# A dense block ahead of the sorted expert tiles, two routing steps at a chunk and a third activation buffer, in a graph-attention and mixture-of-experts kernel

### What is the reference?

```python
def layer(x, adj, in2, W, b, w1, b1, w2, b2, gate_w, gate_b, W1, B1, W2, B2):   # N=4096, D=128, H=256, E=8
    h = in2 @ W.T + b
    logits = (h @ w1 + b1)[:, None] + (h @ w2 + b2)[None, :]
    coefs = softmax(leaky_relu(logits, 0.01) + -1e9 * (1.0 - (adj > 0)), axis=-1)
    x = x + coefs @ layernorm(x)
    xf = layernorm(x)
    probs = softmax(xf @ gate_w + gate_b, axis=-1)
    top2_vals, top2_idx = top_k(probs, 2)
    cw = zeros((N, E)).at[arange(N)[:, None], top2_idx].add(top2_vals)
    for e in range(E):
        y = gelu(xf @ W1[e] + B1[e], approximate=False) @ W2[e] + B2[e]
        x = x + cw[:, e, None] * y
    return x
```

### What does the change do?

Eight dense steps (supertile 5) are placed before the sorted tiles; the other sixteen stay behind them. Both kinds go through one list, `ITEMS`, with the same two-deep PSUM alternation. Routing takes up to two of its steps at a chunk of supertile 6; the coefficients of supertile 5 form a routing group of their own, computed during supertile 7. The activation buffer `hd` of the dense steps has three entries rather than two, and GELU waits for the low half of the step three back. A row's share now travels in the row, so the eviction of a sorted tile multiplies by it and the later weighing on GpSimd is gone. The low and high parts of a tile's second product are added in PSUM rather than by the eviction. The split of `b2` is made by ScalarE and VectorE.

```diff
+    GR = 3
     HEAD = 5
-    GROUP = ((0, HEAD * TS), (HEAD * TS, NK))
+    GROUP = ((0, HEAD * TS), (HEAD * TS, HEAD * TS + TS), (HEAD * TS + TS, NK))
     NT = (2 * HEAD * ST + E * (TW - 1)) // TW
     STEPS_D = [(s, e) for s in range(HEAD, NS) for e in range(E)]
     ND = len(STEPS_D)
+    ITEMS = [("dense", j) for j in range(E)] + [("tile", t) for t in range(NT)] + [("dense", j) for j in range(E, ND)]
+    FIRST = E
...
-        hd = g_row[:, 0:2 * FC * ST].rearrange("p (r f t) -> p r f t", r=2, f=FC)
+        hd = g_row[:, 0:GR * FC * ST].rearrange("p (r f t) -> p r f t", r=GR, f=FC)
...
-        share = gr[:, 2496:2560].rearrange("p (v n) -> p v n", v=2)
+        share = rows[:, 0:HEAD * TS, D + 1:D + 3].rearrange("p n v -> p v n")
...
+            sp.wait_ge(b2_lo, 1)
+            sp.dma_start(b2hl[1:2], b2_low).then_inc(b2_split, 16)
...
+                if t == XR:
+                    store_dense(HEAD)
...
-            def split_b2():
-
-                pool.wait_ge(b2_in, 32)
...
-                pool.tensor_scalar(row_id[:, 0:n1], row_id[:, 0:n1], float(N), None, ALU.add).then_inc(ids_moved, 1)
+                pool.tensor_scalar(row_id[:, 0:n1], row_id[:, 0:n1], float(N), None, ALU.add)
+                pool.tensor_copy(share[:, 0], share[:, 1]).then_inc(ids_moved, 1)
...
-                for v in range(2):
-                    for i in range(TS):
-                        ins = pool.tensor_scalar(yin[:, s, v, i], yin[:, s, v, i], share[:, v, s * TS + i:s * TS + i + 1], None,
-                                                 ALU.mult)
-                ins.then_inc(weighed, 1)
-                pool.wait_ge(weighed, s + 1)
...
+                    if p == 0 and s > HEAD:
+                        route_exp(s - HEAD - 1)
...
+                        act.activation(b2hl[0:1], b2_raw, ACT.Copy, scale=W_SCALE).then_inc(b2_hi, 1)
...
                     act.wait_ge(dh_ready, FC * j + f + 1)
-                    need(act, dlow_done, j - 1)
-                    act.activation(hd[:, j % 2, f], bank[:, HD[j % 2][f], :], ACT.Gelu,
-                                   bias=b1T[:, FC * STEPS_D[j][1] + f:FC * STEPS_D[j][1] + f + 1],
-                                   scale=1.0 / (X_SCALE * W_SCALE)).then_inc(dgelu_done, 1)
+                    need(act, dlow_done, j + 1 - GR)
+                    act.activation(hd[:, j % GR, f], bank[:, HD[ITEMS.index(("dense", j)) % 2][f], :], ACT.Gelu,
+                                   bias=b1T[:, FC * e + f:FC * e + f + 1], scale=1.0 / (X_SCALE * W_SCALE)).then_inc(dgelu_done, 1)
 
             def high_dense(j):
                 act.wait_ge(dgelu_done, FC * (j + 1))
                 need(act, d2_done, j + 1 - HRD)
-                act.activation(hdh[:, j % HRD], hd[:, j % 2], ACT.Copy, scale=C_SCALE).then_inc(dhigh_done, 1)
...
+            for i, (kind, m) in enumerate(ITEMS):
+                if i + 1 < len(ITEMS) and ITEMS[i + 1] == ("tile", 0):
+                    act.wait_ge(expert_ready, 1)
+                if i + 1 < len(ITEMS) and ITEMS[i + 1][0] == "tile":
+                    copy_x(ITEMS[i + 1][1])
+                if kind == "tile":
+                    experts.append(act.value_load(expert[0:1, m:m + 1], min_val=0, max_val=E - 1))
+                    gelu(m)
+                else:
+                    gelu_dense(m)
+                if i > 0 and ITEMS[i - 1][0] == "dense":
+                    high_dense(ITEMS[i - 1][1])
...
+                    if s == HEAD + 1 and (4 <= k < 10 or k >= 13):
+                        next(routers[0], None)
...
+                    if s == 2 and k == 26:
+                        dve.wait_ge(b2_hi, 1)
+                        dve.wait_ge(wsplit, 2)
+                        dve.scalar_tensor_tensor(b2_low, b2_raw, W_SCALE, b2hl[0:1], ALU.mult, ALU.subtract).then_inc(b2_lo, 1)
+                    if s == HEAD + 1 and k == 0:
                         route_a(0)
-                    if s == HEAD + 1 and (6 <= k < 19 or k >= 23) or last:
+                    if s == HEAD + 1 and (3 <= k < 10 or k >= 13):
                         next(routers[0], None)
+                    if last and k == 0:
+                        route_a(1)
+                    if last and k >= 5:
+                        next(routers[1], None)
...
-                both = bank[:, YB[t % 2], :].rearrange("p (s v d) -> p s d v", s=TP, v=2)
...
-                dve.tensor_reduce(y_sb[:, t % YR], both, AX_X, ALU.add).then_inc(y_done, 1)
+                for i in range(TP):
+                    ins = dve.tensor_scalar(y_sb[:, t % YR, i], bank[:, YB[(FIRST + t) % 2], D * i:D * i + D],
+                                            xt[:, t % XR, i, D + 1:D + 2], None, ALU.mult)
+                ins.then_inc(y_done, 1)
...
+                if j % E == 0:
+                    dve.wait_ge(cw_ready, 1 if j == 0 else 2)
+                    dve.wait_ge(x2_kept, s + 1)
...
+            post_0(NS - 1)
+            for i, (kind, m) in enumerate(ITEMS):
+                if i == 1:
+                    post_a(NS - 1)
+                    post_sum(NS - 1)
+                    post_b(NS - 1, 0)
+                if i > 0 and ITEMS[i - 1][0] == "dense":
+                    low_dense(ITEMS[i - 1][1])
+                if i == 1:
+                    dve.wait_ge(post_step, (NS - 1) * POST + 1)
+                    post_b(NS - 1, 1)
+                if kind == "tile":
+                    high(m)
+                if i >= LAG:
+                    finish(ITEMS[i - LAG])
+                if kind == "tile":
+                    low(m)
+                if i == 3:
                     post_b(NS - 1, 2)
                     dve.wait_ge(post_step, (NS - 1) * POST + 2)
                     post_b(NS - 1, 3)
-                if t == STD + 2:
+                if i == 4:
                     post_c(NS - 1)
-                if t == LOGIT + 1:
+                if i == 8:
                     post_d(NS - 1)
-                if t == EXP:
-                    route_a(1)
-                if t > EXP:
-                    next(routers[1], None)
-            dve.wait_ge(cw_ready, 1)
-            dve.wait_ge(x2_kept, NS)
-            for j in range(ND):
-                if j > 0:
-                    low_dense(j - 1)
-                if j < LAG:
-                    evict(NT - LAG + j)
-                else:
-                    add_dense(j - LAG)
+                if i == CHOOSE:
+                    route_a(2)
+                if i > CHOOSE:
+                    next(routers[2], None)
             low_dense(ND - 1)
-            for j in range(ND - LAG, ND):
-                add_dense(j)
+            for item in ITEMS[-LAG:]:
+                finish(item)
...
-                    if s == HEAD + 1 and k == 20:
+                    if s == HEAD + 1 and k == 11:
...
+            def ffn1(i, t):
                 e = experts[t]
                 pe.wait_ge(xtT_ready, t + 1)
-                need(pe, gelu_done, t - 1)
+                if i >= 2:
+                    gelu_of(ITEMS[i - 2])
...
+                mm(dst.rearrange("p (s d) -> p s d", d=D), scale16[:],
+                   b2_[:, bass.ds(e * D, D)].unsqueeze(1).to_broadcast([2, TP, D]), start=True, stop=False)
                 for f in range(FC):
-                    w2 = w2_[:, bass.ds(e * (FC * 2 * D) + f * 2 * D, 2 * D)]
-                    w2h = w2_[:, bass.ds(e * (FC * 2 * D) + f * 2 * D, D)]
-                    for i in range(TP):
-                        mm(dst[:, i], hh[:, r, f, P * i:P * i + P], w2, start=(f == 0 and i == 0), stop=False)
-                        mm(dst[:, i, 0:D], hl[:, r, f, P * i:P * i + P], w2h, start=False, stop=False)
-                ins = mm(dst[:, :, 0:D], scale16[:], b2_[:, bass.ds(e * D, D)].unsqueeze(1).to_broadcast([2, TP, D]),
-                         start=False, stop=True)
+                    w2h, w2l = (w2_[:, bass.ds(e * (FC * 2 * D) + (2 * f + v) * D, D)] for v in range(2))
+                    for k in range(TP):
+                        y = dst[:, D * k:D * k + D]
+                        hh_, hl_ = (w[:, r, f, P * k:P * k + P] for w in (hh, hl))
+                        mm(y, hh_, w2h, start=False, stop=False)
+                        mm(y, hh_, w2l, start=False, stop=False)
+                        ins = mm(y, hl_, w2h, start=False, stop=(f == FC - 1 and k == TP - 1))
...
+            def second(i):
+                kind, m = ITEMS[i]
+                if kind == "tile":
+                    ffn2(i, m)
+                else:
+                    ffn2_dense(i, m)
+
+            for i, (kind, m) in enumerate(ITEMS):
+                if i + 1 < len(ITEMS) and ITEMS[i + 1][0] == "tile":
+                    t = ITEMS[i + 1][1]
+                    if t == 0:
+                        pe.wait_ge(expert_ready, 1)
+                    experts.append(pe.value_load(expert[0:1, t:t + 1], min_val=0, max_val=E - 1))
+                    turn_x(t)
+                if kind == "tile":
+                    ffn1(i, m)
+                else:
```

(111 more changed lines are left out.)

73 lines of the change are left out of this document (14 added, 59 removed).

### What does the profiler show before the change?

One profiled execution on the slowest core, in us unless ns is written; L12 is line 12 of the kernel. 1 busy time (PEld: TensorE's weight loads), 2 busy tenths in 40 slices (PEclk: granted clock), 3 DMA queues, 4 the chain that ended last, 5 costly groups with the idle time before them and its releaser, 6 DMA issues.

```text
span 512.0 us, 6657 instructions
## 1 busy us (share of the span) xinstructions
PE 424.5 (83%) x2198; PEld 227.1 (44%) x2198; DVE 375.0 (73%) x792; ACT 182.5 (36%) x315; POOL 229.0 (45%) x262
## 2 busy tenths in 40 slices
PE   3799999999899799999999998004698998888884
PEld 3682434345234244453444443003466764555553
DVE  0437679898999998989999995001677976566656
ACT  1529910123210210202212021003767765666562
POOL 8902302011029520121000577671476778759990
PEclk9999999999999999999999999555989999999999
DMA  6999999999719999398000011114133311181002
GB/s 190 182 106 105 105 106 216 160 152 92 73 12 102 193 173 105 29 84 81 1 1 0 1 48 48 48 53 143 33 94 92 98 58 37 37 225 37 28 22 63
DMA packets 45398, 43.96 MB, mean 86 GB/s; under 512 B 4419, under 2 KB 41555, under 8 KB 45109
## 3 DMA queue, kind: packets, MB, share of 16 engines
q0 software_dynamic: 20928, 25.13, 41.0%
q1 hardware_dynamic: 23684, 18.39, 13.0%
q10 hardware_dynamic: 752, 0.02, 0.1%
HBM read 81.86 MB, written 11.99 MB: 183 GB/s over the span
## 4 chain that ended last, share of the span: by engine, by line
DVE 33%; PE 31%; ACT 12%; POOL 9%; DMA 8%; issue 7%; ACTq 0%; SPq 0%; DVEq 0%; POOLq 0%
DVE c L999 15%; PE bank L1219 15%; POOL sorted_x L509 9%; DVE maskT L1072 6%; ACT maskT L710 4%; DMA x<-in_x 4%; DVE maskT L767 4%; ACT g_row L703 3%; PE bank L1135 3%; DMA share<-in_L_gnn_inlayer 3%; PE bank L1283 2%; PE bank L1254 2%; DVE xs L841 2%; ACT share L591 1%; PE bank L1267 1%
## 5 line engine op out<-in xcount | busy, mean ns | idle before, releaser
L1219 PE MATMUL bank<-c,Y 128*128 128x512 f32 x512 | 236.1, 604 | 14.1 <-DVE c L999 13.2
L999 DVE SCALAR_TENSOR_TENSOR c<-g_row,r_col,maskT 128x512 f32<-128x512 f32 x256 | 189.5, 781 | 13.3 <-PE bank L1219 10.7
L1219 PEld LDWEIGHTS bank<-c,Y 128*128 128x128 f32 x512 | 90.8, 189 | 142.9 <-DVE c L999 83.7
L523 POOL DMA_INDIRECT choice_y<-Y,mask x54 | 62.9, 1164 | 24.2 <-issue 14.9
L504 POOL TENSOR_TENSOR rows<-xn,rows 128x512 f16<-128x512 f32 x6 | 8.8, 1468 | 121.4 <-ACT rows L634 121.4
L509 POOL DMA_INDIRECT sorted_x<-rows,share x40 | 47.7, 1192 | 23.4 <-DVE share L970 11.6
L1072 DVE SCALAR_TENSOR_TENSOR maskT<-g_row,maskT 128x1024 f16<-128x1024 f32 x24 | 31.1, 1296 | 31.3 <-ACT maskT L710 31.3
L1254 PE MATMUL bank<-ident,mask 128*128 128x128 f16 x108 | 11.1, 228 | 38.8 <-DMA mask<-sorted_x 33.6
L703 ACT ACTIVATE g_row<-bank,b1T 128x512 f32<-128x512 f32 x48 | 30.5, 684 | 33.3 <-DVE maskT L1072 31.4
L437 POOL DMA_DIRECT2D mask<-in_adj x24 | 15.8, 665 | 57.8 <-DVE maskT L767 57.6
L767 DVE STREAM_TRANSPOSE maskT<-mask 128x1024 uint32<-128x1024 uint32 x32 | 39.5, 1236 | 0.0
(11 more groups left out here) (195 smaller groups left out, 687.1 us busy)
## 6 DMA issues: line engine op xcount, KB each, us to landing
mask<-in_adj POOLq DMA_DIRECT2D x24, 512.0 KB, 17.6
mask<-in_adj POOLq DMA_DIRECT2D x32, 128.0 KB, 26.2
mask<-sorted_x SPq DMA_DIRECT2D x27, 132.0 KB, 2.2
sorted_x<-share SPq DMA_DIRECT2D x2, 1584.0 KB, 11.3
maskT<-choice_y SPq DMA_DIRECT2D x10, 256.0 KB, 4.8
share<-in_L_gnn_inlayer SPq DMA_DIRECT2D x2, 1024.0 KB, 10.2
share<-in_x POOLq DMA_DIRECT2D x8, 256.0 KB, 12.4
out<-x SPq DMA_DIRECT2D x8, 256.0 KB, 2.3
```

Of the source, the lines that this page charges most:

```text
L523: pool.indirect_dma_start(out=choice_y, out_offset=bass.IndirectOffsetOnAxis(ap=xt_id[:, t % XR, i, D:D + 1].bitcast(U32), axis=0), in_=y_ ...
L999: dve.scalar_tensor_tensor(c[:, k % CR].rearrange("p (s i) -> p s i", i=32), g_row[:, s * ST:s * ST + ST].rearrange("p (s i) -> p s i", i= ...
L1219: mm(bank[:, par, :], Y[:, k], c[:, k % CR], start=(k == 0), stop=(k == NK - 1)).then_inc(c_used, 1)
```

### How fast was the old version?

| | before |
|---|---|
| median of 3 runs | 515.39 us (514.81 to 516.31) |
| the profiled execution | 514.22 us, span 512.0 us |
| TensorE matmul busy | 424.5 us, 83% |
| VectorE busy | 375.0 us, 73% |
| ScalarE busy | 182.5 us, 36% |
| GpSimd busy | 229.0 us, 45% |
| GpSimd writes rows to their slots (line 509) | from 286.80 us to 347.1 us |
| mean granted TensorE clock | 0.963 |

### What did the forecast say?

TensorE's 33.6 us wait for sorted rows and the 3.56 us dense loop bound the kernel; 28 us moved into the wait, about 10 off tiles, 7 off steps, 4 from earlier start: span 462 against 512.0; expected 465 us, between 455 and 480.

### Did it help?

Faster: a run takes 7.6% less time than it did.

| | before | after |
|---|---|---|
| median | 515.1 us (513.95 to 516.31, 4 runs) | 476.14 us (475.18 to 476.78, 4 runs) |
| ratio to before | | 0.9242, 95% interval 0.9215 to 0.9269 |
| span of the profiled execution | 512.0 us | 474.1 us |

What follows compares the result with a forecast made beforehand.

Steps and rivals of the forecast that it cites:

- the tile stage: Sorted tiles, about 70 us before: freed of the slow clock and most normalization work, they should take about 59 us, to 407.
- The main cause: After the last supertile TensorE waits 33.6 us for the sorted rows; eight dense steps moved there fill 28 us.
- The way to end slower: First dense block waits for its own routing, then the scatter's queue, before an unshortened sequence: 520 us, chance of slower 0.02.
- The third buffer entry: Dense steps after the tiles: the loop of about 3.56 us opens, sixteen steps go at 3.15 us, 7 us saved.
- Faster routing: Slots ready at chunk 16 instead of 30: scatter starts about 11 us earlier, rows ready near 340 us, no longer decisive.
- Weighing on GpSimd: GpSimd's weighing was said to be beside the path, its removal giving nothing by itself.
- The forecast sum: Whole kernel: tiles from 348 us to 407, sixteen dense steps to 457, about 5 us draining and storing: span 462 against 512.0.
- tiles begin: End of the first dense block: eight dense steps fill 28 us from 319 us on, so tiles start at 348.
- sixteen steps, draining, storing: After the tiles: sixteen dense steps at 3.15 us, 50 us, to 457, then about 5 us of draining and storing.
- the step that failed: First dense block: eight steps at about 3.3 us each, with the last supertile's normalization and table changes, fill 28 us.

### Experiments: what held the first block

**The normalization moved into the tile stage.** The lines on ScalarE; VectorE and TensorE get the same shift of eight items, and the transposes go to another PSUM bank:

```diff
-                if i == 2:
+                if i == 10:
                     post_std(NS - 1)
-                if i == 3:
+                if i == 11:
                     post_c(NS - 1)
...
-        CHOOSE = 12
+        CHOOSE = 18
```

> The changed kernel with the normalization, transposes and gate logits of the last supertile moved from the first dense block into the tile stage (items 2 to 8 become 10 to 16, the last routing group from item 12 to 18). Theory, that work with its table changes and cross-engine waits is why eight dense steps took about 38 us where 3.1 us each were possible: the block shortens by 8 to 10 us, the tiles pay 1 to 3 us: about 468 us. Rival one, it costs the same wherever it stands, since every engine has to do it: 476 us. Rival two, the rows, loaded from 342 us on, hold the tiles back: at least 472 us.

Measured: 482.64 us, ratio 0.9353 (0.9315 to 0.9391): slower than the changed kernel, so my theory's time was wrong by more than 14 us. TensorE's steps in the block, and the chain that ended last after them, of this kernel:

```profile
334.73 0.37 PE L1336 MATMUL bank<-b2hl,scale 2*128 2x512 f16 x1
337.86 0.37 PE L1336 MATMUL bank<-b2hl,scale 2*128 2x512 f16 x1
346.71 0.60 PE L1336 MATMUL bank<-b2hl,scale 2*128 2x512 f16 x1
```

```profile
337.01 4.43 DMA sorted_x<-rows,share
341.49 2.08 DMA mask<-sorted_x
343.61 0.61 PE bank L1266 x4
```

The block did run at 3.1 us a step, until the first tile's rows, not there before 343.6 us, stopped TensorE (rival two). The clock fell with it, 0.66 granted on average from 340 to 350 us. And from the block's last second product to the first one of the later dense steps passed 73.5 us (353.80 to 427.25), against 63.7 us (357.61 to 421.29) in the changed kernel: the tiles paid 10 us for the normalization. So the work is not free among the tiles; rival one, that it costs the same wherever it stands, is nearer the truth than the theory, but at 482.6 us it cost more there.

**The same work in the block, in another order.** On VectorE the reciprocal deviation goes ahead of item 3's addition and the rows' low half to the head of item 4; on ScalarE the transposes' copy goes ahead of item 6's GELU:

```diff
+                if i == 4:
+                    post_c(NS - 1)
                 if i > 0 and ITEMS[i - 1][0] == "dense":
                     low_dense(ITEMS[i - 1][1])
+                if i == 3:
+                    post_b(NS - 1, 2)
+                    dve.wait_ge(post_step, (NS - 1) * POST + 2)
+                    post_b(NS - 1, 3)
...
```

> The changed kernel with the last supertile's normalization kept in the first dense block, but put ahead of what it waited behind: on VectorE the reciprocal deviation before the adding of item 3 and the low half of its rows at the head of item 4, on ScalarE the copy of its transposes before the GELU of item 6. Theory, a good part of the block's excess is ScalarE and TensorE waiting for small steps queued behind others (2.7 us before the normalized rows, 1 to 2 us at the transposes): 471 to 473 us. Rival, the excess is ScalarE's own added work (two table changes, four normalizations, two copies, about 6 us) and the order is worth nothing: 476 us.

Measured: 473.34 us, ratio 0.92 (0.9174 to 0.9227), whose upper end still overlaps the changed kernel's interval. The next kernel takes the last wait away: in it the lines of item 3 stand above `low_dense` too.

> The changed kernel with the last supertile's normalization kept in the first dense block and reordered as in the run before this one, and with the reciprocal deviation put also ahead of the low half of item 3 on VectorE, which waits for ScalarE. There ScalarE still stood 1.66 us for it. Theory, that wait lies on the block's chain: 472 us, 4 us under the changed kernel. Rival, it only moves to the next wait: 473.3 us, as with the order before.

Measured: 469.55 us, ratio 0.9134 (0.9113 to 0.9155), clear of the changed kernel's interval and faster than both. What VectorE ran in the changed kernel before ScalarE got the reciprocal:

```profile
332.32 1.23 DVE L1069 SCALAR_TENSOR_TENSOR maskT<-g_row,maskT 128x1024 f16<-128x1024 f32 x1 [3.06 <-ACT maskT L701]
333.47 1.12 DVE L1082 SCALAR_TENSOR_TENSOR x<-bank,share,x 128x128 f32<-128x128 f32 x4
334.50 0.17 DVE L850 RECIPROCAL rs<-sd 128x4 f32<-128x4 f32 x1
```

The normalized rows on ScalarE, in the changed kernel and then in this one:

```profile
331.24 1.05 ACT L701 ACTIVATE maskT<-g_row 128x1024 f16<-128x1024 f32 x1
335.01 1.65 ACT L619 ACTIVATE xn<-xs,nmr,rs 128x128 f32<-128x128 f32 x4 [2.72 <-DVE nmr L852]
```

```profile
330.87 1.05 ACT L701 ACTIVATE maskT<-g_row 128x1024 f16<-128x1024 f32 x1
331.81 1.64 ACT L619 ACTIVATE xn<-xs,nmr,rs 128x128 f32<-128x128 f32 x4
```

The wait is gone, and the block's last second product starts at 351.02 instead of 357.61 us. Of these 6.6 us the block itself gave 6.0, from 31.4 to 25.5 us between its first and its last second product; the first one stood 0.6 us earlier. The medians differ by 6.6 us.

**The square root's two table changes.** Identity in place of the last supertile's square root:

> The changed kernel with the square root in the last supertile's deviation left out (its variance goes through Identity, so its deviation is wrong where the variance is not one); the other seven supertiles keep it. Theory, the two table changes of 1.28 us round that square root stand in ScalarE's queue, the chain of the first block: 473 to 474 us. Rival, they hide behind waits for other engines: 476 us.

Measured: 474.88 us, ratio 0.9224 (0.9193 to 0.9255), which overlaps the changed kernel's. In the trace both changes of 1.28 us are gone, yet the block's last second product starts at 357.29 us, 0.3 us earlier. They mostly hide behind the other waits: ScalarE's wait for the reciprocal is still 2.71 us.

### Experiments: tiles and the last steps

**The bias matmul of a tile at its end.** It is issued last, as in the kernel before.

> The changed kernel with the bias matmul of a sorted tile's second product moved from its start to its end, where the kernel before has it. Theory, a gap of 0.1 us before it and one of 0.1 us behind it are why a tile takes 2.14 us instead of 1.9: 27 tiles gain 3 to 5 us: 472 us. Rival, four more matmuls and the same columns cost it, or the scatter of GpSimd sets the pace through the ring: 476 us.

Measured: 476.9 us, ratio 0.9269 (0.9243 to 0.9294). No gain; a tile takes 2.18 us (its transposes at 376.94 and, ten tiles on, at 398.78 us), as in the changed kernel, where sixteen tiles from 375.87 to 410.96 us took 2.19 each, against 1.93 in the kernel before. The four more matmuls are not the cause by themselves: the twelve of a tile's second product start 0.06 us apart and pass in 0.67 us, the eight of before in 0.66. The difference lies in pauses: 0.42 us from the last matmul of the first product over the bias matmul to the second product (0.11 before, with the bias at the end) and 0.28 to 0.43 us before the next tile's transposes. With the bias matmul at the end the first pause is gone, and from it to the transposes pass 0.44 to 0.48 us, against 0.25 to 0.32 before. Nor is it the ring that GpSimd empties: VectorE's eviction never waited for a free entry. What makes TensorE pause was not settled.

**GpSimd's last additions left out** (the routed tokens' expert results are then missing from the output).

> The changed kernel with GpSimd's ten last additions of 128x512 left out (the routed tokens' expert results are not added to their rows). Theory, these additions slow VectorE's low halves from 1.24 to 1.9 us and stretch five or six steps from 3.1 to 3.45 us: without them 474 us. Rival, nothing but GpSimd's own time is in them: 476 us.

Measured: 474.65 us, ratio 0.9221 (0.919 to 0.9252). The medians differ by 1.5 us and their intervals overlap, so the rows have to say it. VectorE in the changed kernel, just before and while GpSimd adds (from 447.23 us):

```profile
444.67 1.23 DVE L1069 SCALAR_TENSOR_TENSOR maskT<-g_row,maskT 128x1024 f16<-128x1024 f32 x1 [0.86 <-ACT maskT L701]
445.81 1.12 DVE L1082 SCALAR_TENSOR_TENSOR x<-bank,share,x 128x128 f32<-128x128 f32 x4
...
454.55 1.92 DVE L1069 SCALAR_TENSOR_TENSOR maskT<-g_row,maskT 128x1024 f16<-128x1024 f32 x1 [0.48 <-ACT maskT L701]
456.39 1.11 DVE L1082 SCALAR_TENSOR_TENSOR x<-bank,share,x 128x128 f32<-128x128 f32 x4
```

The low half (line 1069), which reads two tensors in SBUF, grows from 1.23 to 1.92 us; the addition (line 1082), which reads PSUM, does not grow. GpSimd's own addition (line 549) took 2.13 us beside it, against 1.26 us in the kernel with weighing put back, where at 485.69 us VectorE had ended. Without GpSimd's additions the steps stay at 3.06 to 3.13 us up to the last one, which is shorter:

```profile
452.71 0.37 PE L1333 MATMUL bank<-b2hl,scale 2*128 2x512 f16 x1
455.77 0.37 PE L1333 MATMUL bank<-b2hl,scale 2*128 2x512 f16 x1
458.90 0.37 PE L1333 MATMUL bank<-b2hl,scale 2*128 2x512 f16 x1
```

### Why was the prediction right, and what it missed?

**The main cause was named and is shown.** The kernel became faster, 515.1 to 476.1 us, above all because TensorE got work for the time in which it had waited for the sorted rows. With the dense block alone put back behind the tiles the kernel took 497.5 us, and TensorE ran nothing for 21.1 us, until 339.37 us. That is 21 of the 39 us. The way to end slower that the forecast named, a block that waits for its own routing, did not occur: TensorE's first dense matmul started at 318.94 us, right behind the last supertile.

**The third buffer entry.** The forecast was that a dense step falls from 3.56 us, the loop of GELU, high half and low half, to 3.15 us and saves 7 us in sixteen steps. Right: undisturbed steps took 3.1 us, and with two entries again the kernel took 484.9 us, 8.7 more, of which 2.4 arose in the first block.

**Faster routing.** The forecast was a scatter that starts 11 us earlier, rows ready near 340 us and, with the block ahead, no longer decisive. The slots were ready 13.9 us earlier, but the scatter started only 8 us earlier (278.76 us), because GpSimd first had to make other rows, and its first write took 1.34 us where it had taken 7.69. So the 340 us came out partly by luck: the loads were issued at 339.59 us, 9.8 earlier. That they no longer decide was right: with slow routing again the kernel took 477.6 us, within the intervals. In the kernel before, the same routing alone gave 9.8 us, because there the rows were what TensorE waited for.

**Weighing on GpSimd.** The forecast called it beside the path, giving nothing by itself. For the old kernel as it stood that fits its trace, in which GpSimd ended at about 499 us and VectorE at 509; taking it out alone was not tried. As a statement about the change it was wrong: with the rest of the change in place and weighing put back, the kernel took 498.9 us, 22.8 more, because GpSimd then works until 487 us and the last stores follow. Whether carrying the share in the rows gives time alone is not shown; it let the other parts have theirs.

**Where the missing 12 us were.** The forecast sum was a span of 462 us, against 474.1 measured. Its "about 70 us" of tiles in the old kernel, from 351.55 us, put the border between tiles and steps at 421.6 us, which is where 24 steps of 3.56 us and 5 us of draining and storing begin when they are counted back from the end at 512.0. Counted back the same way, with sixteen steps at their measured mean of 3.14 us, the border in the changed kernel is at 418.8 us (an estimate; the stages overlap). Two terms were too small:

| term | forecast | measured |
|---|---|---|
| tiles begin | 348 us | 353.35 us (first matmul of a tile's first product) |
| the tile stage | 59 us | 65.5 us (to that border) |
| sixteen steps, draining, storing | 55 us | 55.3 us |

The first: the step that failed was "about 3.3 us each with the last supertile's normalization and table changes among them", which the forecast made into 28 us (eight times 3.3 is 26.4). From the first to the last second product of the block passed 31.4 us for seven steps, 4.5 each. Table changes were not it: with the two round the square root gone, the block ended 0.3 us earlier. It was order. ScalarE stood 2.72 us for a reciprocal on VectorE that took 0.17 us but was queued behind the low half and the addition of a dense step, and TensorE and GELU stood behind ScalarE in turn. With the same work put in an order in which small steps precede what does not need them, the block ended 6.6 us earlier and the kernel took 469.55 us. Its steps then took 3.6 us each; what keeps them above 3.3 was not taken apart. Moving the work out of the block instead, among the tiles, cost 6.5 us: 482.6 us.

The second: the forecast's 59 us are 27 tiles at the old kernel's steady 1.92 us and some 7 us more. A tile took 2.18 us instead, and 27 times the difference is 7 us, about what is missing. The stretch of the tiles had been 68 us in the old kernel (from 353.52 us, the first product there), so it gave 2.6 us and not the forecast's 10. The change had cut the second product into matmuls of 128 columns. These pass in 0.67 us a tile, as the old ones did in 0.66; what grew are TensorE's pauses round them, and moving the bias matmul back to its old place only moved a pause. Their cause stays open, and adding in PSUM was not undone by itself.

The third held. The steps hide a small loss all the same: while GpSimd added the tokens' results, VectorE's low half took up to 2.18 us, mostly 1.92, instead of 1.23, and a step 3.44 instead of 3.1. From the first to the last second product of the sixteen steps passed 47.1 us, with the additions left out 45.5. The Trainium skill, SBUF — State Buffer, section SBUF: two separate sides, says that a VectorE instruction with two SBUF inputs and a GpSimd instruction that reads SBUF exclude each other on a shared port pair. The rows agree: VectorE's instruction with one of its large inputs in PSUM kept its 1.12 us, and GpSimd's addition took 2.13 us beside the low halves and 1.26 us where VectorE had nothing left to do.

**The parts do not add up.** The four undoings cost 21.4, 22.8, 8.7 and 1.5 us, 54 together, for a change that brought 39. The end is the latest of several chains (TensorE with its steps, the scattered rows, GpSimd's closing work), and putting back any one of them can make that one the latest. A term of a sum is only worth what the next chain leaves of it. The addition in PSUM, the split of `b2` on other engines and the routing group of its own were not undone.

### What carries over to other kernels?

When TensorE waits for data that another engine scatters, look for work that needs none of it, and then check the engines that had ended just before the last one: here GpSimd's closing work would have taken back 22.8 of 39 us. Where a chain through several engines is threaded into a pipelined loop, list for each of its small steps what stands ahead of it in that engine's queue and does not feed it; this alone gave 6.6 us, where dropping two table changes gave 1.3 us, not clear of noise, and moving the chain elsewhere lost 6.5. Undo each part of a change once it is in place, and try it alone in the old kernel: routing was worth 9.8 us in one and some 1.5, not clear of noise, in the other. When a kernel is counted back from its end, count the new one by the same border.

### What did the runs show of the hardware?

A function table change on ScalarE took 1.28 us, and the next activation started right behind it:

```profile
326.99 1.28 ACT L609 ACT_TABLE_LOAD   x1
328.28 0.30 ACT L609 ACTIVATE sd<-mv,eps 128x4 f32<-128x4 f32 x1
```

The Trainium skill, ScalarE: Activation LUTs, section What ACT_TABLE_LOAD costs, gives 1283 ns for the load, with which the trace agrees, and 1380 ns more of draining, which no row here shows: ScalarE's instruction before the load ended at 326.97 us.

In the kernel with the normalization among the tiles TensorE stood 3.93 us for the first rows, until 343.61 us. The granted clock was 0.50 from 342 to 347.5 us and 1.00 again from 349 us on, and matmuls of 512 columns that had started 0.22 us apart (2.4 GHz) started 0.43 us apart (1.2 GHz). So a short wait cost more than its own length, some 2.5 us more by an estimate: half of the 5 us that TensorE then worked at the low clock.
